# Flamingo stack on one core: keys and scores in bursts of four row groups at the ends of the channel heads, and part of a sum of routed rows on GpSimd

### What does this kernel compute?

```python
x = x + jnp.tanh(g_xattn[2]) * _L2_xattn_ref(_layernorm(x, axis=-1), ctx_2048, ...)
x = x + jnp.tanh(g_ffn[2]) * _L2_ffn_ref(_layernorm(x, axis=-1), ...)   # 16 experts, top 2, and 2 shared
x = x + jnp.tanh(g_xattn[3]) * _L3_xattn_ref(_layernorm(x, axis=-1), ctx_2048, ctx_2048, ...)
x = x + jnp.tanh(g_ffn[3]) * _L3_ffn_ref(_layernorm(x, axis=-1), ...)   # 16 experts, top 4, and 1 shared

def _L3_xattn_ref(q, k, v, gamma):                 # (B, 128, 256), h = 8 heads of 16 rows
    qk = jnp.einsum('bhdq,bhdl->bhql', qh, kh) / sqrt(16)
    sm = jax.nn.softmax(qk, axis=-1)
    return gamma * jnp.einsum('bhql,bhdl->bhdq', sm, vh)
```

### What does the change do?

Four things change in `channel_heads`:

1. Keys: from step `LAST_FOURS` = 116 on, `keys_at` gives four items at steps 116, 120 and 124 and none at 118, 122 and 126. They go to banks `k % 6` (`key_bank`), since no scores are left; `key_owner` names the key whose exponential frees the bank, and at step 116 PE waits for all 128 maxima.
2. Scores: `scores_at` gives items 0 to 3, 4 to 7 and 8 to 11 at steps -14, -10 and -6, in fours, and then pairs as before. PE waits there for 4, 6 and 8 bias additions.
3. From batch 4 on (`POOLED`), the two weighted expert rows are multiplied and added by POOL in `head_join(b + 4)`, behind `head_factors(b + 3)` in its loop. DVE keeps bn_stats and what follows, and waits for `summed`. SP waits for the last of these sums before it loads layer 3's experts.
4. Batch 15 issues 24 scatters instead of 28, and `late` is 12 instead of 8.

```diff
...
@@ -1174,3 +1174,3 @@
                                  "rx", "l", "ltaken", "tri", "marked", "sel", "counted", "cntc", "rown", "placed",
-                                 "pown", "padded", "ct", "cc", "bias", "ba", "joined", "hvar", "lown",
+                                 "pown", "padded", "ct", "cc", "bias", "ba", "joined", "scaled", "summed", "hvar", "lown",
                                  "lrooted"))
@@ -1196,3 +1196,3 @@
             count_in = (11, 16)
-            scatter_in = {13: 6, 14: 6, 15: 28}
+            scatter_in = {13: 6, 14: 6, 15: 24}
             gf = carve([P, 1])
@@ -1208,4 +1208,10 @@
 
+            POOLED = 4
+
             def join_place(k, i):
-                return 2 * i + k + 1 if k < 2 else 4 * k + i + 1
+                if k < 2:
+                    return 2 * i + k + 1
+                return 4 * k + i + 1 if k < POOLED else 4 * POOLED + 2 * (k - POOLED) + i - 1
+
+            LAST_FOURS = N * NB - 12
 
@@ -1214,2 +1220,24 @@
 
+            def key_bank(k):
+                return ST[k % TB] if k < LAST_FOURS else bank[k % LEAD]
+
+            def key_owner(k):
+
+                if k < LAST_FOURS:
+                    return k - TB
+                if k - LEAD >= LAST_FOURS:
+                    return k - LEAD
+                return max(m for m in range(LAST_FOURS) if m % TB == k % TB) if k % LEAD >= SB else None
+
+            def scores_at(t):
+                first = t + AHEAD
+                if t < -2:
+                    return range(first, first + 4) if first % 4 == 0 else ()
+                return range(first, min(first + 2, N * NB))
+
+            def keys_at(t):
+                if t >= LAST_FOURS:
+                    return range(t, min(t + 4, N * NB)) if t % 4 == 0 else ()
+                return range(max(t, 0), max(t + 2, 0))
+
             def steps():
@@ -1226,3 +1254,3 @@
                     sp.dma_start(pairs_of[:, t0:t1], of_token[:, t0:t1, 0:2, :]).then_inc(rows_in[i], 16)
-                sp.wait_ge(joined, join_place(NB - 1, 1))
+                sp.wait_ge(summed, 2 * (NB - POOLED))
                 load_experts(sp, 3)
@@ -1244,2 +1272,15 @@
 
+                def head_join(k):
+                    at = 2 * (k - POOLED)
+                    pool.wait_ge(rows_in[sum(k >= t0 for t0, _ in loads) - 1], 16)
+                    pool.wait_ge(b_added, 8)
+                    for i in range(2):
+                        nc.gpsimd.tensor_scalar(pairs_of[:, k, i, :], pairs_of[:, k, i, :], weight[:, k, i:i + 1], 1.0,
+                                                ALU.mult, ALU.mult).then_inc(scaled, 1)
+                    for i in range(2):
+                        pool.wait_ge(scaled, at + i + 1)
+                        if i:
+                            pool.wait_ge(summed, at + 1)
+                        nc.gpsimd.tensor_tensor(x[:, k, :], x[:, k, :], pairs_of[:, k, i, :], ALU.add).then_inc(summed, 1)
+
                 nc.gpsimd.memset(half[:], 1.0).then_inc(mask_ready, 1)
@@ -1315,2 +1356,4 @@
                         head_factors(b + 3)
+                    if POOLED <= b + 4 < NB:
+                        head_join(b + 4)
                     for t, i in itertools.islice(sent, scatter_in.get(b, 0)):
@@ -1391,4 +1434,4 @@
                 def pair(t):
-                    queries = [divmod(s, N) for s in (t + AHEAD, t + AHEAD + 1) if s < N * NB]
-                    keys = [divmod(k, N) for k in (t, t + 1) if 0 <= k < N * NB]
+                    queries = [divmod(s, N) for s in scores_at(t)]
+                    keys = [divmod(k, N) for k in keys_at(t)]
                     for bs, ns in queries:
@@ -1405,4 +1448,7 @@
                             pe.wait_ge(k_ready, 2 * (b + 1))
-                        if N * b + n >= TB:
-                            pe.wait_ge(e_ready, N * b + n - TB + 1)
+                        if N * b + n == LAST_FOURS:
+                            pe.wait_ge(m_ready, N * NB)
+                        owner = key_owner(N * b + n)
+                        if owner is not None and owner >= 0:
+                            pe.wait_ge(e_ready, owner + 1)
                     for j in range(2):
@@ -1419,3 +1465,3 @@
                             rows = slice(32 * g, 32 * g + 32)
-                            last = nc.tensor.matmul(ST[(N * b + n) % TB][:, j * L:(j + 1) * L],
+                            last = nc.tensor.matmul(key_bank(N * b + n)[:, j * L:(j + 1) * L],
                                                     km[b % 2][rows, j, c * P:(c + 1) * P], xm[b % 2][rows, j, :],
@@ -1443,4 +1489,4 @@
                         continue
-                    if t < 8 - AHEAD:
-                        pe.wait_ge(b_added, t + AHEAD + 2)
+                    if t in (-14, -10, -6):
+                        pe.wait_ge(b_added, {-14: 4, -10: 6, -6: 8}[t])
                     pair(t)
@@ -1484,3 +1530,3 @@
                             act.wait_ge(pv_done, C * (b - 1) + n // G + 1)
-                        nc.scalar.activation(eT[:, n].rearrange("p j q -> p (j q)"), ST[t % TB][:], ACT.Exp,
+                        nc.scalar.activation(eT[:, n].rearrange("p j q -> p (j q)"), key_bank(t)[:], ACT.Exp,
                                              scale=HD ** -0.5).then_inc(e_ready, 1)
@@ -1535,2 +1581,4 @@
                         dve.wait_ge(rows_in[sum(k >= t0 for t0, _ in loads) - 1], 16)
+                    elif k >= POOLED and i == 2:
+                        dve.wait_ge(summed, 2 * (k - POOLED + 1))
                     else:
@@ -1667,3 +1715,3 @@
                         peaks(s)
-                    if 2 <= b + 4 < NB and n in (2, 3, 4, 5, 7):
+                    if 2 <= b + 4 < NB and n in ((2, 3, 4, 5, 7) if b + 4 < POOLED else (4, 5, 7)):
                         join(b + 4, (2, 3, 4, 5, 7).index(n))
@@ -2503,3 +2551,3 @@
             channel_heads(rt, scattered)
-            mixture(3, rt, carve, LAST, scattered, 8)
+            mixture(3, rt, carve, LAST, scattered, 12)
             combine_last()
```

2 lines of the change are left out of this document (1 added, 1 removed).

### What did one profiled run look like?

One profiled execution on the slowest core, in us unless ns is written; L12 is line 12 of the kernel. 1 busy time (PEld: TensorE's weight loads), 2 busy tenths in 40 slices (PEclk: granted clock), 3 DMA queues, 4 the chain that ended last, 5 costly groups with the idle time before them and its releaser, 6 DMA issues. The chain is left out here.

```text
span 1303.0 us, 25544 instructions
## 1 busy us (share of the span) xinstructions
PE 1089.4 (84%) x7222; PEld 799.5 (61%) x7223; DVE 766.5 (59%) x2814; ACT 494.2 (38%) x1309; POOL 577.3 (44%) x910
## 2 busy tenths in 40 slices
PE   4568799999999983999997999958887795799970
PEld 4355688877777761566655766634554554688860
DVE  6767443244444444687754655457888846555547
ACT  0046221223333320566563234414665532244430
POOL 5550027713333343555561524444333566455550
PEclk9998699999999995899998999977998966899995
DMA  9788962213333327111010234340000622366648
GB/s 399 212 259 280 340 218 108 107 57 110 106 106 106 106 86 314 50 52 64 2 38 22 98 87 134 122 157 1 2 2 2 242 82 84 114 164 164 164 120 320
DMA packets 92301, 169.45 MB, mean 130 GB/s; under 512 B 11102, under 2 KB 70750, under 8 KB 91230
## 3 DMA queue, kind: packets, MB, share of 16 engines
q1 hardware_dynamic: 72393, 107.63, 27.1%
q0 software_dynamic: 17664, 48.91, 10.4%
q10 hardware_dynamic: 2160, 11.86, 2.2%
HBM read 82.75 MB, written 85.61 MB: 129 GB/s over the span
## 5 line engine op out<-in xcount | busy, mean ns | idle before, releaser
L2177 PE MATMUL bank<-weights,xT 128*128 x832 | 240.8, 412 | 0.2 <-ACT xT L2271 0.2
L1999 POOL DMA_INDIRECT slots_out<-weights,y_rows x128 | 122.8, 959 | 134.8 <-DVE y_rows L2443 89.6
L2177 PEld LDWEIGHTS bank<-weights,xT 128*128 128x128 f32 x832 | 142.5, 191 | 24.6 <-issue 0.7
L1993 POOL DMA_INDIRECT slots_in<-xn_wide,row_in x106 | 102.4, 966 | 101.3 <-DMA slots_in<-xs_wide 49.8
L1999 POOL DMA_INDIRECT slots_out<-pack,y_rows x80 | 76.7, 959 | 142.8 <-DVE y_rows L2443 135.3
L2271 ACT COPY xT<-bank 128x256 f32<-128x256 f32 x208 | 77.4, 372 | 116.9 <-PE bank L2169 116.5
L1412 PE MATMUL bank<-ctx,weights 32*128 32x256 f32 x512 | 79.6, 451 | 33.0 <-DVE weights L1566 26.9
L2088 PE MATMUL bank<-xT,weights 128*128 128x256 f32 x416 | 104.5, 396 | 2.3 <-ACT xT L2235 2.3
L1485 ACT ACTIVATE weights<-bank 128x512 f32<-128x512 f32 x128 | 72.6, 596 | 72.0 <-PE bank L1420 72.0
L2420 DVE TENSOR_TENSOR weights<-weights,bank 128x128 f32<-128x128 f32 x128 | 36.8, 288 | 102.4 <-ACT weights L2275 102.4
L1566 DVE TENSOR_REDUCE weights<-bank 128x2 f32<-128x512 f32 x128 | 85.6, 681 | 10.3 <-PE bank L1412 9.8
(11 more groups left out here) (428 smaller groups left out, 2456.4 us busy)
## 6 DMA issues: line engine op xcount, KB each, us to landing
slots_in<-xs_wide SPq DMA_DIRECT2D x16, 2112.0 KB, 19.0
weights<-slots_in SPq DMA_DIRECT2D x96, 132.0 KB, 2.3
xs_wide<-slots_in SPq DMA_DIRECT2D x72, 132.0 KB, 2.3
weights<-slots_out SPq DMA_DIRECT2D x17, 512.0 KB, 11.5
rows<-slots_out SPq DMA_DIRECT2D x16, 512.0 KB, 3.3
weights<-in_l_gu SPq DMA_DIRECT2D x1, 7040.0 KB
pack<-slots_in SPq DMA_DIRECT2D x40, 132.0 KB, 2.1
weights<-in_l_gu ACTq DMA_DIRECT2D x1, 4608.0 KB, 14.4
```

What stands on the lines that cost most here:

```text
L1993: pool.indirect_dma_start(out=slots_in, in_=xn_wide[:, t, :], in_offset=None, out_offset=bass.IndirectOffsetOnAxis(ap=row_in[:, t, i:i + 1 ...
L1999: pool.indirect_dma_start(out=slots_out, in_=y[:, n % U, :], in_offset=None, out_offset=bass.IndirectOffsetOnAxis(ap=y_rows[:, n % U:n % U ...
L2177: last = nc.tensor.matmul(out, xT[:, n.c % 2, c, :], flat(gu_w[:, ds(e, 1), c, :]), start=(c == 0), stop=(c == C - 1 and layer != 2))
```

### How fast was the old version?

| | us |
|---|---|
| median of 3 runs (lowest, highest) | 1308.56 (1308.42, 1309.82) |
| the profiled execution | 1305.17 |
| its span, first to last instruction | 1303.0 |
| PE / DVE / POOL / ACT busy | 1089.4 / 766.5 / 577.3 / 494.2 |
| granted TensorE clock, mean | 0.918 |

### What did the forecast say?

The prediction took the middle to be bound by turns between engines and the tail by TensorE at 1.2 GHz. It saved 9.0 + 3.2 - 0.6 = 11.6 us, median 1297.0 us (chance 0.60), range 1291.7 to 1304.7.

### What happened to the run time?

The kernel now needs 1.1% less time.

The changed kernel takes 1293.67 us (median of 4 runs, 1292.51 to 1294.78) against 1308.49 (4 runs, 1307.88 to 1309.82): ratio 0.9885, interval 0.9868 to 0.9902, so 12.8 to 17.3 us faster, 14.8 by the medians. The forecast was 1297.0. The profiled execution of the changed kernel took 1293.85 us, with a span of 1292.1.

The account below looks back on a forecast made before the run.

Parts of the forecast that it names:

- The tail: Channel heads' end, step 116 on: keys by fours shorten TensorE's row and restore its clock; 9.0 us, ends 5.0 and 10.9.
- The cap: GpSimd's 16 earlier scatters end at 1069.7, so its next can start at most 10.9 us sooner.
- The even batches: Batches 1 to 8: moving weighted-row adds to GpSimd saves VectorE 0.35 us per batch, 2.8 us in all.
- The first add: VectorE's first weighted-row add (L1539) lies where VectorE waits for TensorE anyway; moving it gives nothing.
- The routed batches: Batches 9 to 11: adds leaving VectorE gain 1.7 us; interference between VectorE and GpSimd costs 1.3, ends 0 and 4.
- The start: Scores by fours at the stage's start: the third burst waits for six maxima, costing 0.6 us, ends 0 and 1.5.
- The moves without cost: Later load of the last experts, and four scatters moved from the heads' block into the mixture's: no cost claimed.
- The sum: Whole kernel: 9.0 + 3.2 - 0.6 = 11.6 us saved, median 1297.0 us.
- (1): Rival: the clock stays low through the tail, which gains 5.0 instead of 9.0 us; 1301.0 us, chance 0.18.
- (2): Rival: in batches 2 to 11 GpSimd becomes the chain, its root late for ScalarE; 1320 us, chance 0.06.
- (3): Rival: only scatters move, the heads' block ends no earlier; tail gains 5.4 us, 1300.6 us, chance 0.10.
- (4): Rival: GpSimd's port lock holds VectorE in all routed batches, 9 us instead of 1.3; 1304.7 us, chance 0.06.

### Why was the prediction right, point by point?

- **The tail.** Forecast 9.0 us with 10.9 as the cap; the keys alone give 11.89 at the placing of the second group and 10.82 at the last scatter. The mechanism was right, both halves of it: the clock returned after the turn to four row groups, 2.3 us after the first burst began and not 5 as I had assumed, and that is 8.8 of the 12.0 us that the keys alone take off the way to the copied count; turns and wait are 3.2. The term that was mis-sized is the 9.0. With 2.3 us in place of 5 the prediction's own sum gives some 14; 2 of them went into waits, since TensorE idles 2.36 of 12.70 us behind the clock's return and idled 0.77 of 23.60 before. That I expected of exponentials, but they are the smaller part: 0.27 us ahead of one burst and 0.19 ahead of the last value matmuls, while a wait of 0.63 ahead of transposes at 1060.45 is VectorE's.
- **The cap.** It was worked out for the keys alone, and there it held (10.82). With the adds it lies 2.95 us further on, since GpSimd's earlier scatters start that much sooner too. I had not added this up: the caps of my range did, but the sentence on GpSimd did not. The wait of 11.24 us did not shrink to 2 or 3, as I wrote, but to nothing, with 0.78 us in another place.
- **The even batches.** Forecast 2.8 us, measured 2.91; period 9.9 forecast, 9.88 measured, with L1622 right behind the transposes. The first add gave nothing, as read from its wait of 0.23 us.
- **The routed batches.** Forecast 1.7 - 1.3 = 0.4 us, measured 0.0, or 0.2 against the adds on VectorE in an otherwise changed kernel. Both terms were too large: the adds are 1.1 to 1.5 us and the blocking 0.8. The rest of the measured 2.0 and 1.8 was TensorE's clock, the same in both, which I had not counted there.
- **The start.** Forecast a loss of 0.6 us. There is none after batch 3. I took the first 30 us of the stage for a row in which each delay stays; the delay was made good in the next two batches. TensorE's clock came back 3.6 us sooner there; that this alone made it good isn't shown.
- **The moves without cost.** The load of the experts: nothing. The scatters: 0.4 us, not nothing.
- **The sum.** 9.0 + 3.2 - 0.6 = 11.6 us was forecast for the way to the end, and 13.46 are there at the start of the routed loop (10.80 of the keys alone and 2.95 of the adds would be 13.75). The tail gave 1.8 us more than its term and the start 0.6; the adds' 2.95 against 3.2 and the 0.3 us by which the parts don't add up took half a microsecond back. That the profiled execution took 1293.85 us where 1293.6 was forecast is luck: the part ahead of the stage took 3.0 us longer in it. The remaining 1.3 us of the 14.8 between the medians have no place in the stage; what lies outside it varies by as much from run to run.
- **The rivals.** The clock did not stay low (1). GpSimd did not become the chain (2): ScalarE's normalisation at 956.49 stands without a wait. The block's end did move with the placing, by 14.55 us (229.72 to 215.17), so not only the scatters moved (3). Blocking in all routed batches (4) took 0.8 of the 9 us allowed for it.

### What carries over to other kernels?

Where TensorE is the bound at its lower clock although it has work all the time, look at how much of the array its matmuls use: here work for idle row groups, useful or not, brought the upper clock back, and that was worth almost three times the saved turns. Put a helper engine's extra work where the helper waits, and not beside the busiest stretch of the engine that it relieves: the same adds were worth 0 us while the routed batches ran and 2.0 us four batches earlier, of which 0.8 is blocking and 1.0 a fall of TensorE's clock that moved. After a large gain look for the next queue in line (here GpSimd's scatters and the border between two blocks) before shortening the same path again.

### What did the runs show of the hardware?

- A row made up of pairs of two row groups, value matmuls and transposes ran at 1.2 GHz for 23.60 us before and for 25.95 with the adds alone, while TensorE had work in 22.83 and 25.18 of them. The same pairs with more row groups at work had 2.4 GHz after the first of them. The Trainium skill (TensorE: Matmul & The Clock Gate, Part 1: The HAM clock gate) lets the clock follow how busy the engine has been; these rows have work almost throughout, and the lower clock stayed.
- Sixteen records of four row groups take 1.15 us (2.09 at the lower clock) in either order, groups taken in turn or two by two, and eight records of two groups take 1.13 (2.08). Filling the other groups was free in time: a filled pair took 2.02 us from its start to the next work (1050.77 to 1052.79), at the lower clock.
- VectorE's tensor_scalar on 128 x 112 took 0.69 us beside GpSimd's add and 0.22 without, its tensor_tensor 0.44 against 0.28, its copy of 128 x 16 0.31 against 0.18. The maxima from PSUM (L1614) took 683 ns in the median in both.
